# A gated expert layer and a one-bit feed-forward layer on one core: two tiles' norms moved into the expert stage, gathers reordered, two butterfly levels cut in halves, the last tile's level moved to VectorE

## The diff under test

It moves work between and along the engines' lists. At the start POOL scales item 3 before the seventh and later gathers, four gathers follow, and item 4's scale comes before the last five; VectorE makes both remaining `ct_lower` blocks before it normalises item 3; TensorE starts the first product before the second item's transposes, which it does in the middle of that product; the cast of a table of column numbers goes from VectorE to ScalarE. At the border of the two stages the layer norms of tiles 2 and 3 (the third and the fourth) are taken earlier: statistics inside items 15 and 16, the normalising right after, the scale by `ln_scale_first`, and the integers in passes 1 and 2. Levels 0 and 1 of tile 0 are cut into halves of the chunk list (`levels`), and the first halves are made in item 17. Weight clips 2 and 3 of the third matrix are made one item earlier. TensorE takes tile 0's first transposes behind the first products of pass 2 instead of ahead of them (`opening`). In the drain VectorE makes the difference and the sum of the last tile's level 3, and TensorE runs the plain `hadamard` in place of the doubled one.

The diff, without declarations and without lines that only follow from these:

```diff
@@ -269,8 +268,8 @@
                 sp.wait_ge(xq_set, t + 1)
-                if t == 1:
-                    sp.wait_ge(gate_done, 1)
+                if t >= 1:
+                    sp.wait_ge(gate_done, NQ * (t - 1) + 1)
                 if t >= 2:
@@ -327,17 +326,16 @@
             n = item_scale(1, n)
-            for t in range(3, 6):
+            for t in range(3, 7):
                 gather(t)
             n = item_scale(2, n)
-            for t in range(6, 10):
-                gather(t)
             n = item_scale(3, n)
-            for t in range(10, 14):
+            for t in range(7, 11):
                 gather(t)
             n = item_scale(4, n)
-            for t in range(14, NT):
+            for t in range(11, NT):
                 gather(t)
+
             def ffn_scale(t, n):
@@ -388,14 +386,19 @@
                     n = ffn_scale(k - 12, n)
-            pool.wait_ge(factor_c_set, 1)
-            ffn_factors(0)
+                if k == NI - 3:
+                    pool.wait_ge(factor_c_set, 1)
+                    ffn_factors(0)
+                if k == NI - 2:
+                    ffn_factors(1)
+                    n = ffn_scale(2, n)
+            n = ffn_scale(3, n)
             for t in range(NT + 4):
...
                     y_int_scale(t - 3)
-                if t + 1 < NT:
+                if 1 <= t and t + 1 < NT:
                     ffn_factors(t + 1)
-                    if t >= 1:
+                    if t >= 3:
                         x_int_scale(t + 1)
@@ -499,10 +502,9 @@
             x_transposes(0, 0)
-            x_transposes(1, 1)
-            spin(2)
+            spin(4)
             pe.wait_ge(tables_set, 1)
-            first_product(0)
+            first_product(0, lambda: x_transposes(1, 1))
             first_product(1, lambda: a_transposes(0))
@@ -597,12 +599,15 @@
                     m = (n - 3) % NQ
-                    if had_:
+                    opening = isinstance(t, int) and t == 2 and n == 0
+                    if had_ and not opening:
                         mix_transposes(t - 2, b, n)
...
                         gate_up(t, b, n)
+                    if opening:
+                        mix_transposes(t - 2, b, n)
                     if had_:
@@ -613,24 +618,12 @@
-            def last_transposes(p):
-
-                if p == 0:
-                    pe.wait_ge(mixed_set, NT)
-                f32_transposes(ps_mT[p % 2], lambda c: mixed[:, (NT - 1) % 2, 2 * (p % 2), 4 * (p // 2) + c, :], mT_done)
-
-            def last_hadamard(p):
-
...
-                for c in range(4):
-                    nc.tensor.matmul(end_had[p % 2][:, c * P:(c + 1) * P], mT[:, upper, c, :], had, start=True, stop=False)
-                    last = nc.tensor.matmul(end_had[p % 2][:, c * P:(c + 1) * P], mT[:, lower, c, :],
-                                            had if p % 2 else neg_had[:, :], start=False, stop=True)
-                last.then_inc(had_done, 1)
+            def last_transposes(n):
+
+                pe.wait_ge(mixed_set, NT)
+                if n == 2:
+                    pe.wait_ge(last_sum_set, 1)
+                f32_transposes(ps_mT[n % 2], lambda c: mixed[:, (NT - 1) % 2, 1 - n // 2, 4 * (n % 2) + c, :], mT_done)
@@ -656,20 +649,16 @@
                 had_b(3)
-                for p in range(2):
-                    pe.wait_ge(mT_set, B * NQ + p + 3)
-                    last_transposes(p)
                 pe.wait_ge(res_set, A - 1)
                 down_product_int(A, A % 2, 0)
-                pe.wait_ge(y_set, B * NQ + 3)
-                last_hadamard(0)
-                for p in range(2, 4):
-                    last_transposes(p)
-                pe.wait_ge(y_set, B * NQ + 4)
-                last_hadamard(1)
-                for p in range(2, 4):
-                    pe.wait_ge(y_set, C * NQ + p - 1)
-                    last_hadamard(p)
+                for n in range(2):
+                    pe.wait_ge(mT_set, B * NQ + n + 3)
+                    last_transposes(n)
+                for n in range(NQ):
+                    pe.wait_ge(y_set, B * NQ + n + 3)
+                    hadamard(C, n, end_had[n % 2])
+                    if n < 2:
+                        last_transposes(n + 2)
                 for m in range(1, NQ):
@@ -713,6 +704,8 @@
         def _(act_e):
+            act_e.wait_ge(in_small, 16)
+            nc.scalar.activation(iota_bf[:, :], cst[:, C_IOTA:C_IOTA + P], ACT.Copy).then_inc(iota_set, 1)
             act_e.wait_ge(in_gate, 16)
@@ -815,6 +808,7 @@
                     first_silu(3)
+                    ln_normalise(2, 0)
@@ -864,19 +858,19 @@
                         y_widen(t_rnd, b_rnd, m)
-                    if xt and n == 0:
+                    if isinstance(t, int) and t == 1:
+                        if n == 0:
+                            ln_round(2, 0)
+                            ln_normalise(3, 1)
+                    elif isinstance(t, int) and t == 2:
+                        if n == 0:
+                            ln_round(3, 1)
+                    elif xt and n == 0:
                         ln_normalise(t + 1, 1 - b)
-                    if xt and n == 2:
+                    elif xt and n == 2:
                         ln_round(t + 1, 1 - b)
@@ -914,18 +908,18 @@
                 y_evacuate(B, B % 2, 3, end_had[1])
-                last_evacuate(0)
-                last_evacuate(1)
                 integers(A, 2)
+                mT_evacuate(C, 0)
+                mT_evacuate(C, 1)
                 integers(A, 3)
-                last_evacuate(2)
-                last_evacuate(3)
-                last_y(0)
-                last_y(1)
+                y_evacuate(C, C % 2, 0, end_had[0])
+                mT_evacuate(C, 2)
+                y_evacuate(C, C % 2, 1, end_had[1])
+                mT_evacuate(C, 3)
                 end_integers(B, 2, 0)
-                last_y(2)
+                y_evacuate(C, C % 2, 2, end_had[0])
                 end_integers(B, 3, 1)
-                last_y(3)
+                y_evacuate(C, C % 2, 3, end_had[1])
                 end_integers(C, 1, 2)
@@ -1123,8 +1109,8 @@
             ct_lower(2)
+            ct_lower(3)
             normalise(3, 1)
-            ct_lower(3)
             update(0)
@@ -1185,6 +1173,19 @@
                    sg[:, n % 2, :], ALU.mult).then_inc(prod_set, 1)
+
+            def butterfly_part(b, n, half, part):
+
+                src, dst = ((prod[:, b, :, :], bfly[:, :, :]), (bfly[:, :, :], prod[:, b, :, :]))[n]
+                groups = FC // 2 ** (n + 2)
+                own = slice(groups * part, groups * (part + 1))
+                src, dst = (a.rearrange("p (g two h) m -> p g two (h m)", two=2, h=2 ** n)[:, own] for a in (src, dst))
+                return tt(dst[:, :, half], src[:, :, 0], src[:, :, 1], ALU.subtract if half else ALU.add)
+
+            def levels(n, part):
+
+                st.did(butterfly_part(0, n, 0, part))
+                return st.did(butterfly_part(0, n, 1, part))
@@ -1218,10 +1219,12 @@
                     multiply(0, 0, 1)
+                    dve.wait_ge(prod_set, 2)
+                    level_a = levels(0, 0)
                 if k == NI - 1:
...
                     dve.wait_ge(prod_set, NQ)
-                    level = st.did(butterfly(0, 0, 0))
+                    level_b = levels(0, 1)
                 dve.wait_ge(item_done, k - 1)
@@ -1241,9 +1244,14 @@
                     ln_aggregate(2, 0, st)
+                if k == NI - 3:
+                    ln_stats(3, 1, st)
+                    ln_aggregate(3, 1, st)
                 if k == NI - 2:
...
                     ln_quantise(1, 1)
+                    st.wait(level_a)
+                    levels(1, 0)
                 if i == 3 and w < 3:
@@ -1254,14 +1262,9 @@
                         weight_clip(j // 4, j % 4)
-                for c in range(3):
-                    if k == (14, 16, 17)[c]:
+                for c in range(4):
+                    if k == (14, 16, 16, 17)[c]:
                         weight_clip(2, c)
-            level = st.did(butterfly(0, 0, 1))
-            weight_clip(2, 3)
-            st.wait(level)
-            st.did(butterfly(0, 1, 0))
-            level = st.did(butterfly(0, 1, 1))
             dve.wait_ge(item_done, NI - 1)
@@ -1300,6 +1303,8 @@
                         ln_quantise(t + 1, o)
+                    if isinstance(t, int) and t == 2 and n == 1:
+                        ln_quantise(3, 1)
                     if rnd and n == 0 and gu:
@@ -1373,10 +1378,11 @@
                     last = butterfly(c, n, 1)
-                    if n == 1:
-                        level = st.did(last)
-                    else:
-                        last.then_inc(mixed_set, 1)
+                    level = st.did(last)
+                st.wait(level)
+                butterfly(c, 3, 1).then_inc(mixed_set, 1)
+                dve.wait_ge(mixed_set, NT)
```

(19 more changed lines are left out.)

43 lines of the change are left out of this document (15 added, 28 removed).

## The computation

```python
x = x + tanh(g_xattn) * moe(layernorm(x), token_ids, ctx, ctx, ctx)   # silu(h @ Wg.T) * (h @ Wu.T) @ Wd.T of the token's expert
x = x + tanh(g_ffn)   * ffn(layernorm(x), w_gate, w_up, w_down)
def ffn(x):
    inner = silu(bitlinear(x, w_gate)) * bitlinear(x, w_up)   # 2048 wide
    return bitlinear(fwht(inner), w_down)                     # bitlinear: round x to 8 bits per token, w to -1, 0, 1
```

## The kernel as it stood

| what | value |
|---|---|
| median of three runs (lowest, highest) | 436.11 us (433.99, 436.82) |
| the profiled execution's own time | 434.2 us |
| its span, first to last instruction | 432.4 us |
| busy: TensorE, VectorE, ScalarE, POOL | 91%, 84%, 67%, 42% of the span |
| mean granted TensorE clock | 0.978 of full speed |

### One profiled run, no edit

One profiled execution on the slowest core, in us unless ns is written; L12 is line 12 of the kernel. 1 busy time (PEld: TensorE's weight loads), 2 busy tenths in 40 slices (PEclk: granted clock), 3 DMA queues, 4 the chain that ended last, 5 costly groups with the idle time before them and its releaser, 6 DMA issues.

```text
span 432.4 us, 7406 instructions
## 1 busy us (share of the span) xinstructions
PE 395.1 (91%) x2199; PEld 275.7 (64%) x2233; DVE 362.5 (84%) x645; ACT 291.5 (67%) x450; POOL 179.7 (42%) x210
## 2 busy tenths in 40 slices
PE   1796999999999996689999999999999999999991
PEld 0354888788887572466666666666666666667850
DVE  5786567868885589599999999999999999998860
ACT  4535576777874332258788878878878878877960
POOL 0678201103202002265655765666576575522101
PEclk9999999999999999699999999999999999999997
DMA  7749346046000000231552453354255245154231
GB/s 253 248 147 414 138 167 225 1 152 238 2 13 2 0 14 9 52 63 33 90 123 53 95 121 74 76 117 96 63 109 117 53 104 127 38 111 109 51 96 49
DMA packets 48968, 43.66 MB, mean 101 GB/s; under 512 B 42672, under 2 KB 42800, under 8 KB 46896
## 3 DMA queue, kind: packets, MB, share of 16 engines
q1 hardware_dynamic: 44224, 27.11, 21.7%
q0 software_dynamic: 4720, 16.26, 15.6%
HBM read 21.33 MB, written 4.19 MB: 59 GB/s over the span
## 4 chain that ended last, share of the span: by engine, by line
PE 82%; DVE 7%; issue 3%; POOL 2%; DMA 2%; ACT 1%; SPq 0%; DVEq 0%; POOLq 0%; ACTq 0%
PE bank L458 23%; PE bank L589 12%; PE bank L582 12%; PE bank L558 11%; PE bank L565 11%; PE bank L420 9%; POOL xs L311 1%; DMA xs<-x_dram,order 1%; DVE prod L1186 1%; PE bank L630 1%; PE bank L470 1%; PE bank L526 1%; PE bank L631 1%; PE bank L688 1%; DVE mixed L1200 1%
## 5 line engine op out<-in xcount | busy, mean ns | idle before, releaser
L582 PEld LDWEIGHTS bank<-cst,mT 128*128 128x128 f32 x480 | 63.4, 194 | 10.6 <-issue 1.8
L558 PE MATMUL bank<-wq,xqT 128*128 128x512 bf16 x230 | 60.5, 382 | 6.6 <-DMA xqT<-xq 5.9
L582 PE MATMUL bank<-cst,mT 128*128 128x128 f32 x480 | 63.9, 277 | 1.0 <-ACT mT L835 1.0
L565 PE MATMUL bank<-wq,xqT 128*128 128x512 bf16 x233 | 62.0, 383 | 0.4
L589 PE MATMUL bank<-wq,yqT 128*128 128x512 bf16 x227 | 59.0, 379 | 0.7
L860 ACT ACTIVATE sg<-bank,gate_s 128x512 f32<-128x512 f32 x60 | 41.0, 684 | 13.3 <-PE bank L558 13.2
L403 POOL DMA_INDIRECT out_dram<-res,order x16 | 19.4, 1215 | 72.0 <-DVE res L1292 70.1
L1186 DVE TENSOR_TENSOR prod<-bank,sg 128x512 f32<-128x512 f32 x64 | 43.3, 677 | 5.9 <-PE bank L565 4.6
L823 ACT ACTIVATE y<-y,yqs 128x512 int8<-128x512 f32 x56 | 40.2, 718 | 11.0 <-POOL yqs L368 11.0
L835 ACT ACTIVATE mT<-bank 128x512 f32<-128x512 f32 x60 | 35.4, 593 | 14.1 <-PE bank L420 14.1
L565 PEld LDWEIGHTS bank<-wq,xqT 128*128 128x128 bf16 x240 | 23.6, 99 | 29.0 <-issue 1.1
(11 more groups left out here) (160 smaller groups left out, 850.4 us busy)
## 6 DMA issues: line engine op xcount, KB each, us to landing
mixed<-mixed POOLq DMA_DIRECT2D x15, 512.0 KB, 5.2
stage<-ctx_dram SPq DMA_DIRECT2D x4, 1024.0 KB, 8.2
stage<-wgate_dram SPq DMA_DIRECT2D x4, 1024.0 KB, 8.6
stage<-wup_dram SPq DMA_DIRECT2D x4, 1024.0 KB, 4.7
stage<-wdown_dram SPq DMA_DIRECT2D x4, 1024.0 KB, 4.8
yqT<-yq SPq DMA_TRANSPOSE x60, 2.4
cst<-consts_dram SPq DMA_DIRECT2D x1, 274.0 KB, 2.9
xs<-x_dram,order POOLq DMA_INDIRECT x16, 4.9
```

Source lines behind the costliest of these rows:

```text
L558: last = nc.tensor.matmul(ps_gate[:, :], xqT[:, b, c, :], wq[:, 0, c * F + 512 * n:c * F + 512 * (n + 1)], start=(c == 0), stop=(c == DC - 1))
L565: last = nc.tensor.matmul(ps_up[n % 2][:, :], xqT[:, b, c, :], wq[:, 1, c * F + 512 * n:c * F + 512 * (n + 1)], start=(c == 0), stop=(c == ...
L582: last = nc.tensor.matmul(bank_[:, c * P:(c + 1) * P], mT[:, n % 2, c, :], had, start=True, stop=True)
```

## Forecast, written ahead of the run

TensorE and VectorE were taken to fill the loop, leaving gains only before and after it. Start 5.2, border 7.1 and tail 1.5 made 13.8 us off 434.2, 420.4; plus 1.0, 421.4 us; range 417 to 428.

## Timing with the edit

The edit saved 3.5% of the run time.

The changed kernel takes **421.09 us** (median of 4 runs, 420.2 to 422.38) against 435.93 us for the kernel before in the same session (433.99 to 436.82): a ratio of 0.965, 95% interval 0.962 to 0.9679. The forecast was 421.4 us. The profiled execution is the longest of the four, 422.38 us, with a span of 420.4 us. In two later sessions the same kernel took 420.01 us (ratio 0.9656, 0.9614 to 0.9698) and 420.51 us (0.964, 0.9613 to 0.9666). Lines of the changed kernel have other numbers, so I go by names.

A forecast was written before the change was run, and what follows sets the result against it.

The forecast's parts named there:

- What bounds the kernel: Feed-forward loop: TensorE and VectorE both full, so gain comes only from reaching the loop earlier and leaving its end faster.
- The start, 5.2 us: Before item 1's down product: 3.00 us of wait and 1.84 of clock go, plus 0.4; ends 3.0 and 6.6.
- The 0.4 for the first product and the cast: Start: TensorE's earlier first product and the cast given to ScalarE together gain 0.4 us; ends 0 and 1.8.
- The late gathers: Start, slower rival: VectorE's two-input operations delay nine gathers, VectorE waits in item 4; 5.6 us slower, 440.8; chance 0.04.
- the rival of the transfers: Start: weight blocks land late and hold `a_upper(2)`, so only 3.0 of 5.2 us is gained, 423.6; chance 0.15.
- The case that would have cost 0.9 us: Start: item 3's scale misses 30.86 and waits through both VectorE blocks to 35.4; start gains 0.9 us less.
- The border, 7.1 us: Between the stages: TensorE's waits of 2.68 and 4.60 us go, VectorE sets the pace; 5.5 + 3.1 - 1.3 - 0.2.
- the cover: Border: VectorE's idle of 3.01 us before item 17 and 1.88 before `a_lower` hides 3.1 us of work moved ahead.
- The last expert product: Border: item 18's `aT_lo` comes 1.2 us later, TensorE's product about 0.9; 0.2 us charged on VectorE.
- The tail, 1.5 us: Drain: 32 fewer doubled matmuls save TensorE some 3.6 us, ScalarE's last copy moves about 0.6; ends 0 and 2.2.
- The sum: Whole kernel: 5.2 + 7.1 + 1.5 = 13.8 us off 434.2, plus 1.0 for the spread of runs, 421.4.
- the low end of the border: Border: each half operation costs as much as a whole one, so the gain is 7.1 - 3.7 = 3.4 us.

The follow-up runs named there:

- e11: Changed kernel with the second item's transposes put back ahead of TensorE's first product; 421.05 us, ratio 0.9656 to the kernel before.
- e4: Changed kernel with TensorE's matmul over the first weight's row sums moved behind item 4's up product; 419.47 us, ratio 0.9617 to the kernel before.
- e0: Changed kernel run again with no edit, in a second session; 420.01 us, ratio 0.9656 to the kernel before.
- e13: Changed kernel run a third time with no edit, in another session; 420.51 us, ratio 0.964 to the kernel before.
- e6: Changed kernel with the last weight block's clip moved ahead of item 17's lower half of the activations on VectorE; 418.8 us, ratio 0.9598 to the kernel before.
- e3: Changed kernel with the tail undone: the last tile's level back on TensorE as doubled matmuls; 422.08 us, ratio 0.9697 to the kernel before.
- e1: Changed kernel with GpSimd's gathers again ahead of the item scales and VectorE's last block again behind item 3's normalising; 425.53 us, ratio 0.9769 to the kernel before.
- e12: Changed kernel with item scales and blocks late again, plus eleven idle matmuls on TensorE ahead of item 1's down product; 424.64 us, ratio 0.9737 to the kernel before.
- e2: Changed kernel with the first two butterfly levels of tile 0 whole again instead of halved; 421.12 us, ratio 0.9676 to the kernel before.

## Review

### Why the prediction was right, step by step

- **What bounds the kernel.** Right: the loop's ten tiles take 156.32 us before and 156.35 after; all the gain lies ahead of it and behind it.
- **The start, 5.2 us.** To item 15's update the three profiles gained 4.53, 5.18 and 5.55 us, 0.3 to 1.1 of it ahead of the first gather and 4.1 to 4.4 behind it. Behind the first gather item 1's lower half came 3.40 us earlier (28.20 to 24.80) and the clock gave 1.56, 4.96 in all at its update, where 3.00 + 1.84 stood, and 0.4 for the rest. The late gathers did not come: VectorE never waited for a gather in item 4.
- **The 0.4 for the first product and the cast.** The first product gave at most 0.1 (e11). The cast gave 0.55: from TensorE's first matmul, which the landing of the first table of constants releases, to the first gather it is 7.63 us before (3.85 to 11.48) and 7.06 to 7.09 in the thirteen profiles with the cast on ScalarE. What else differs ahead of the first gather, -0.3 to +0.6 us, is when that table landed, and no part of the change.
- **What the start lost again.** Some 0.7 of the 4.96 was lost, the rival of the transfers in small: the weight's sum ahead of item 4 waits for the last weight block's row sums, and ScalarE had waited 0.48 us for that block; e4 gives the 0.7 back. So the sum of the start came out right partly by luck: it left this loss to a rival, and without the table's landing the gain is 4.7 to 5.0 us.
- **A rule and a row.** Two gathers beside the two blocks took 1.87 and 1.89 us where one alone takes 1.01 to 1.08. Each of them ended 0.9 us behind the end of a block (33.68 and 35.88 us against 32.78 and 34.99), and so did the worst gather of the kernel before (34.02 against 33.14), while one that began 0.08 us ahead of the blocks took 1.08. That agrees with the Trainium skill, SBUF — State Buffer, section Who interferes with whom, by which a VectorE instruction with two SBUF inputs shuts out a GpSimd instruction that reads SBUF until it ends. The case that would have cost 0.9 us did not arise: item 3's scale ended 0.26 us before the blocks began.
- **The border, 7.1 us.** 7.4 us by the marks in e0 and 7.5 in e13; the first transposes of pass 4 stand at 193.06 us in e0, 12.8 earlier than before, where some 12 were forecast. The idle of 5.5 us went. Of the cover, 3.01 us before item 17 fell to 0.84, and 0.88 + 1.88 before and in item 17 to 1.52: 3.4 us where 3.1 stood. In all VectorE's idle from item 15's update to tile 1's result fell from 11.6 to 3.5 us (e0), and its busy time rose by 0.7 (81.76 to 82.44), where 1.1 was charged and 0.2 for waits. A half took 0.68 us, 0.6 from start to start; eight of them stand for four whole ones and cost about 0.3 more, as counted. The Trainium skill, VectorE: DVE Perf Modes, section on the TRN2 errata, has 691 ns at 512 elements for an fp32 add; the rows' 682 to 686 agree.
- **The last expert product.** Forecast 0.9 us late, measured 1.00, and rightly charged to nothing on TensorE. On VectorE 0.2 us was charged; it waits 0.43 to 0.48 before its last `update`, where it did not wait before. The cover of the half level had the right size in the wrong place: the forecast put it into the wait of 1.88, but it filled the 0.88 ahead of it and only 0.36 of that one. The 1.52 left open was worth 1.1 to 1.2 us more, as e6 shows with the clip.
- **The tail, 1.5 us.** 1.6 to 1.8 by the marks, 2.07 by the medians of e0 and e3. ScalarE's last copy moved 0.8 to 1.0 us where 0.6 stood.
- **The sum.** 13.8 us from span to span was forecast; the first profile shows 12.0, with 1.73 lost to the late transfer, and the two others 14.4 and 14.6. The 1.0 us added for the spread of the runs makes the forecast 14.7 us under the median on which it was built, and the medians of the three sessions lie 14.8, 15.1 and 15.3 us apart. That the forecast lies within 0.3 us of the first median is closer than its parts are right, and is luck to that degree. In the low end of the border 3.7 stands for six times 0.6, which is 3.6; nothing hangs on it.

### What to carry to other kernels

When an engine's list puts a short operation that others wait for behind long ones, its whole delay and the lower clock that follows it are to be had by order alone; e1 shows the two together, and e12's profile shows them apart. Cutting an operation into halves paid here only for the halves that fell into a wait: look up each piece's wait in the trace, and ask which other whole operation (here a clip) would fill it better. And behind each stop that goes, look for the next thing that was nearly late: it stood in the trace here as a matmul that waited for a weight's sums. When parts are worth a microsecond or less, compare stretches between marks in the profiles before medians: e2's 1.1 us was 0.45 at the place of its edit.

### What was not expected

- The same idle of 3.00 us cost 1.56 us of clock in the kernel before and 2.45 us in e1, where the granted clock read 0.76 already in the window of 38 to 40 us; how far the clock's fall reaches into the next work is not read from the idle alone.
- The turn of tile 4's integers (128x512) landed in 2.4 or 2.5 us in ten profiles with the new border and in 4.3 and 4.0 us in two. In those two the 512 KB half sum, issued 1.4 us later, landed in 5.1 us; in seven of the others it took 6.8 or 6.9, but in two (e2 and e13) 5.3, with the integers in time. So it differs from execution to execution of one kernel, and what makes it differ is open.
